# Normalisation on ScalarE for two attention layers, scores biased in PSUM, and a half as wide weight fold on GpSimd

### Which function is being tuned?

```python
x = x + tanh(g_xattn[0]) * L0_xattn(layernorm(x), ctx)      # 16 heads of 8, 77 keys
x = x + tanh(g_ffn[0])   * L0_ffn(layernorm(x))             # shared + top-1 of 8 experts
x = x + tanh(g_xattn[1]) * L1_xattn(ctx, layernorm(x))      # + relative bias[h, q, k], mask
x = x + tanh(g_ffn[1])   * L1_ffn(layernorm(x))             # shared + top-1 of 8 experts
x = x + tanh(g_xattn[2]) * L2_xattn(layernorm(x), ctx)      # 16 heads of 64, mask per query
x = x + tanh(g_ffn[2])   * L2_ffn(layernorm(x))             # butterfly, below
x = x + tanh(g_xattn[3]) * L3_xattn(layernorm(x), ctx)      # rope
x = x + tanh(g_ffn[3])   * L3_ffn(layernorm(x))             # top-2 of 16 experts

def layernorm(x):
    return (x - mean(x)) / sqrt(var(x) + 1e-5)

def L1_scores(q, k):
    return where(mask, einsum('bqhd,bkhd->bhqk', q, k) + bias, -1e9)   # then softmax

def L2_ffn(x):
    h = x @ W_exp + b_exp                          # 128 -> 512
    h = gelu(butterfly(h, up_weights) + up_bias)   # 9 stages of 2x2 mixes, linear
    h = butterfly(h, down_weights)
    return h @ W_con + b_con + down_bias
```

### What does the change do?

The change has three parts. (a) In attention 0 and 1 the tile is normalised by ScalarE as `rstd * x + minus_mean`, where GpSimd computes `minus_mean = -mean * rstd` once per phase; VectorE's normalisation stays in layers 2 and 3. (b) In layer 1 the bias is added to the scores in place, in PSUM; the maximum and the subtraction read PSUM. (c) The up fold works on 512 columns: the first feature of the normalised tile is set to 1, its weights are subtracted from the other rows (a normalised row sums to zero), and the bias takes row 0 of the weights, so the separate copies of the bias, their transposes and the ScalarE bias of the dense phase go.

```diff
-        up_fold = sb("up_fold", 2 * HID)
+        up_fold = sb("up_fold", HID)
...
-                        tr(bank(0, c * P, (c + 1) * P), down_T[:, c * P:(c + 1) * P], ident[:, :])
-                        last = tr(bank(1, c * P, (c + 1) * P), up_fold[:, HID + c * P:HID + (c + 1) * P], ident[:, :])
+                        last = tr(bank(0, c * P, (c + 1) * P), down_T[:, c * P:(c + 1) * P], ident[:, :])
...
+                def layer_norm(t, k):
+                    if t >= 2:
+                        act.wait_ge(s["xnT_psum"], z["xnT_psum"] + t - 1)
+                    run(xin[k][:, :], x[:, t * D:(t + 1) * D], ACT.Identity, scale=rstd[:, t:t + 1], bias=minus_mean[:, t:t + 1])\
+                        .then_inc(s["xn_ready"], 1)
+
+                if l < 2:
+                    layer_norm(0, 0)
+                    layer_norm(1, 1)
                 for t in range(2):
                     normalised(t, t)
                     queries(t, t)
+                if l < 2:
+                    layer_norm(2, 0)
...
                             if l != 2 and exists(t - 1, TILES):
                                 out_copy(t - 1)
+                            if l != 2 and exists(t + 3, TILES):
+                                layer_norm(t + 3, 1 - k)
...
-                        bias = {"bias": up_col[:, c:c + 1]} if kind == "dense" else {}
-                        run(hidT_all[0:cn, h:h + 512], bank(j % 2, parts=cn), FFN[l]["act"], **bias)\
+                        run(hidT_all[0:cn, h:h + 512], bank(j % 2, parts=cn), FFN[l]["act"])\
...
+                    nc.vector.memset(xn_all[:, :].rearrange("p (t e) -> p t e", e=D)[:, :, 0:1], 1.0)
...
-                        tt(by_head(place), src, by_head(bias1_masked[t % 2][:, h * UW:(h + 1) * UW]), ALU.add)\
+                        tt(src, src, by_head(bias1_masked[t % 2][:, h * UW:(h + 1) * UW]), ALU.add)\
                             .then_inc(s["scores_prep"], 1)
                         dve.wait_ge(s["scores_prep"], z["scores_prep"] + u + 1)
-                        src = by_head(place)
                     nc.vector.reduce_max(row_max[p][:, :].rearrange("p (a h) -> p a h", a=2), src, AX.X).then_inc(s["row_max_done"], 1)
                     dve.wait_ge(s["row_max_done"], z["row_max_done"] + u + 1)
                     tt(by_head(place), src, over_keys(row_max[p][:, :]), ALU.subtract).then_inc(s["scores_shifted"], 1)
...
-                for t in range(2):
-                    normalised(t, t, True)
-                    if l == 3:
-                        rotate(t, t)
-                normalised(2, 0, False)
+                if l >= 2:
+                    for t in range(2):
+                        normalised(t, t, True)
+                        if l == 3:
+                            rotate(t, t)
+                    normalised(2, 0, False)
...
-                            if exists(t + 3, TILES):
+                            if l == 2 and exists(t + 3, TILES):
                                 normalised(t + 3, 1 - k, False)
...
                         if n == 0:
                             pool.wait_ge(s["bfly_loaded"], 16 * loads[0])
+                            link(tt(first, first, first_row, ALU.subtract))
+                            link(nc.gpsimd.tensor_copy(first[0:1, :], b_exp))
...
-                        return buf.rearrange("p (r n h s) -> p r n h s", r=2, h=2, s=st)[:, :, :, which, :]
+                        return buf.rearrange("p (n h s) -> p n h s", h=2, s=st)[:, :, which, :]
...
                     tt(temp(0), half(i, 0), weight(0), ALU.mult)
                     link(tt(temp(1), half(i, 1), weight(1), ALU.mult))
                     link(tt(half(o, a), temp(0), temp(1), ALU.add))
+                    if n == STAGES - 1 and a == 1:
+                        link(tt(up_fold[0:1, :], up_fold[0:1, :], up_bias, ALU.add))
...
                     link(tt(rstd[:, :], var_eps[:, :], minus_half[:, :], ALU.pow))
+                    link(tt(minus_mean[:, :], mean_var[:, :].rearrange("p (t c) -> p t c", c=2)[:, :, 0], rstd[:, :], ALU.mult))
+                    link(nc.gpsimd.tensor_scalar(minus_mean[:, :], minus_mean[:, :], -1.0, None, ALU.mult))
...
-                    link(tt(up_fold[:, HID:], up_fold[:, HID:], up_bias, ALU.add))
```

More of the change, by code:

```diff
@@ L138, in flamingo_kernel @@
         rstd = sb("rstd", TILES)
+        minus_mean = sb("minus_mean", TILES)
         var_eps = sb("var_eps", TILES)
@@ L161, in flamingo_kernel @@
         mask2_tile = [sb(f"mask2_tile{s}", SK, u8) for s in range(2)]
-        up_col = sb("up_col", 4)
         masked2 = sb("masked2", 1)
@@ L1226, in _ @@
                     run(down_fold[:, :], bank(0), ACT.Copy)
-                    run(up_col[:, :], bank(1).rearrange("p (c e) -> p c e", e=P)[:, :, 0], ACT.Copy)
                 phase_end(act, no + 1)
@@ L1250, in x_tile, with normalise @@
                 return x[:, ds(t * D, D)]
-            def normalise(t, k, out_tile=None, width=D):
-                return nc.vector.tensor_scalar(xin[k][:, 0:width] if out_tile is None else out_tile, x[:, t * D:t * D + width],
+            def normalise(t, out_tile, first=0, end=D):
+                return nc.vector.tensor_scalar(out_tile, x[:, t * D + first:t * D + end],
                                                mean_var[:, ds(2 * t, 1)], rstd[:, ds(t, 1)], ALU.subtract, ALU.mult)
@@ L1371, in normalised @@
                         dve.wait_ge(s["xnT_psum"], z["xnT_psum"] + t - 1)
-                    normalise(t, k, width=D - 1 if l == 2 else D).then_inc(s["xn_ready"], 1)
+                    end = D - 1 if l == 2 else D
+                    normalise(t, xin[k][:, 0:end], end=end).then_inc(s["xn_ready"], 1)
                 def shift(t, h, p, first_ones):
@@ L1522, in router_phase @@
                 for t in range(TILES):
-                    normalise(t, 0, xn_all[:, t * D:(t + 1) * D]).then_inc(s["xn_ready"], 1)
+                    first = 1 if l == 2 else 0
+                    normalise(t, xn_all[:, t * D + first:(t + 1) * D], first).then_inc(s["xn_ready"], 1)
                 if l == 2:
@@ L1757, in butterfly @@
                         link(tt(half(o, a), temp(0), temp(1), ALU.add))
-            up_bias = region_b[:, 8000:8512]
             def up_butterfly():
-                first, second = region_b[:, 2880:3904], region_b[:, 3904:4928]
-                temps = [region_b[:, 4928:5440], region_b[:, 5440:5952]]
+                first, second, first_row = (region_b[:, 2880 + k * HID:2880 + (k + 1) * HID] for k in range(3))
+                b_exp, up_bias = (region_b[0:1, 4416 + k * HID:4416 + (k + 1) * HID] for k in range(2))
+                temps = [region_b[:, 5440 + k * (HID // 2):5440 + (k + 1) * (HID // 2)] for k in range(2)]
                 w_sb = [region_b[:, 5952:6976], region_b[:, 6976:8000]]
-                sources = ((first[:, 0:HID], d["L2_ffn_W_exp"]), (first[:, HID:2 * HID], rows("L2_ffn_b_exp").to_broadcast([P, HID])),
-                           (up_bias, rows("L2_ffn_up_bias").to_broadcast([P, HID])))
+                sources = ((first, d["L2_ffn_W_exp"]), (first_row, d["L2_ffn_W_exp"][0:1, :].to_broadcast([P, HID])),
+                           (b_exp, rows("L2_ffn_b_exp")), (up_bias, rows("L2_ffn_up_bias")))
                 def load_weights(n):
@@ L1790, in half @@
                     def half(buf, which):
-                        return buf.rearrange("p (r n h s) -> p r n h s", r=2, h=2, s=st)[:, :, :, which, :]
+                        return buf.rearrange("p (n h s) -> p n h s", h=2, s=st)[:, :, which, :]
                     def weight(b):
-                        w = w_sb[n % 2].rearrange("p (r n s c) -> p r n s c", r=1, s=st, c=4)[:, :, :, :, 2 * a + b]
-                        return w.to_broadcast([P, 2, nb, st])
+                        return w_sb[n % 2].rearrange("p (n s c) -> p n s c", s=st, c=4)[:, :, :, 2 * a + b]
                     def temp(k):
-                        return temps[k].rearrange("p (r n s) -> p r n s", r=2, s=st)
+                        return temps[k].rearrange("p (n s) -> p n s", s=st)
                     tt(temp(0), half(i, 0), weight(0), ALU.mult)
```

### What did one profiled run look like?

How to read it: one execution, slowest core, us unless ns; L and a number is a source line. 1 busy time by engine, 2 the same in 40 slices (tenths; PEclk the granted TensorE clock), 3 DMA queues, 4 the chain that set the end, 5 groups by cost and what they waited for, 6 DMA issues and landing times. The chain is left out here.

```text
span 987.3 us, 16276 instructions
## 1 busy us (share of the span) xinstructions
PE 766.9 (78%) x4976; PEld 632.2 (64%) x4977; DVE 596.8 (60%) x1482; ACT 420.8 (43%) x1338; POOL 443.9 (45%) x553
## 2 busy tenths in 40 slices
PE   4999938799975888886599967999877799606950
PEld 3788825599844767674498646777745588506950
DVE  5789825256457899976244355777533477583524
ACT  4455513133323343433034315999932477203530
POOL 2699982589553333312600340455525012157155
PEclk9899977899997799997789989999979799857985
DMA  9941106233124000002111103100050100005642
GB/s 283 270 131 59 46 8 200 71 121 124 58 52 96 1 1 1 1 1 91 49 49 53 41 24 84 28 1 2 1 157 1 29 1 1 1 32 148 172 124 79
DMA packets 91974, 66.43 MB, mean 67 GB/s; under 512 B 21172, under 2 KB 82775, under 8 KB 91911
## 3 DMA queue, kind: packets, MB, share of 16 engines
q1 hardware_dynamic: 82500, 45.64, 16.8%
q0 software_dynamic: 7008, 18.88, 6.1%
q10 hardware_dynamic: 2402, 1.12, 0.4%
HBM read 46.28 MB, written 16.81 MB: 64 GB/s over the span
## 5 line engine op out<-in xcount | busy, mean ns | idle before, releaser
L713 PE MATMUL psum<-keys,qT 128*128 128x308 f32 x320 | 104.1, 454 | 3.1 <-DVE probs L1404 1.3
L1093 ACT ACTIVATE probsT<-psum 128x640 f32<-128x640 f32 x112 | 87.1, 777 | 38.4 <-PE psum L724 38.1
L1809 POOL DMA_INDIRECT xn_all<-sorted_out,pos x48 | 46.1, 961 | 110.8 <-DMA sorted_out<-y_out 77.9
L1656 DVE TENSOR_TENSOR hid<-hid,psum 128x256 f32<-128x256 f32 (+1 forms) x88 | 42.2, 503 | 86.0 <-ACT hid L1188 86.0
L960 PE MATMUL psum<-xnT,region_r 128*128 128x128 f32 (+1 forms) x672 | 88.4, 286 | 0.6 <-DVE region_r L1663 0.6
L960 PEld LDWEIGHTS psum<-xnT,region_r 128*128 128x128 f32 (+1 forms) x672 | 82.3, 196 | 2.1 <-issue 0.8
L1920 POOL DMA_INDIRECT sorted_in<-xn_all,pos x64 | 62.3, 973 | 42.9 <-DVE pos L1563 24.4
L1869 POOL TENSOR_TENSOR region_a<-region_c,region_a 128x1232 f32<-128x1232 f32 x16 | 41.3, 2582 | 83.1 <-DVE probs L1398 40.0
L1087 ACT ACTIVATE probs<-psum,row_max 128x77 f32<-128x77 f32 x256 | 72.4, 457 | 3.1 <-DVE row_max L1390 3.1
L713 PEld LDWEIGHTS psum<-keys,qT 128*128 128x128 f32 x320 | 59.4, 206 | 18.9 <-issue 6.5
L1188 ACT ACTIVATE hid<-psum 128x256 f32<-128x256 f32 (+1 forms) x88 | 37.0, 448 | 80.1 <-PE psum L960 80.1
(11 more groups left out here) (251 smaller groups left out, 2003.9 us busy)
## 6 DMA issues: line engine op xcount, KB each, us to landing
region_b<-in_L_ffn_up_weights POOLq DMA_DIRECT2D x9, 512.0 KB, 4.1
region_c<-in_L_ffn_down_weights POOLq DMA_DIRECT2D x9, 512.0 KB, 4.3
region_a<-in_L_ffn_W SPq DMA_DIRECT2D x2, 2048.0 KB
sorted_in<-y_out SPq DMA_DIRECT2D x2, 2048.0 KB, 13.6
region_c<-sorted_in SPq DMA_DIRECT2D x16, 256.0 KB, 3.1
sorted_out<-region_c SPq DMA_DIRECT2D x16, 256.0 KB, 2.4
xin<-sorted_in SPq DMA_DIRECT2D x48, 64.0 KB, 1.8
sorted_out<-y_out SPq DMA_DIRECT2D x48, 64.0 KB, 1.6
```

Source lines behind the costliest of these rows:

```text
L713: last = mm(o, q[:, :], keys[:, at_k:at_k + UW // 2], start=True, stop=True)
L1093: run(probsT[k][:, :], psum[:, TRANSPOSED:TRANSPOSED + TW], ACT.Copy).then_inc(s["probsT_sbuf"], 1)
L1656: last = tt(hid[k][0:parts, a:b], hid[k][0:parts, a:b], bank(2 + k, a, b, parts=parts), ALU.mult)
L1809: pool.indirect_dma_start((keys if c else xn_all)[:, t * D:(t + 1) * D], None, sorted_out[l][c], bass.IndirectOffsetOnAxis(ap=pos[c][:, t: ...
```

### What were the times without the change?

| | value |
|---|---|
| median of 3 runs | 984.13 us |
| profiled execution | 989.2 us, span 987.3 us |
| mean granted TensorE clock | 0.893 of full speed |
| TensorE busy | 766.9 us (78%) |
| VectorE busy | 596.8 us (60%) |
| ScalarE busy | 420.8 us (43%) |
| GpSimd busy | 443.9 us (45%) |

### What was expected?

The prediction took TensorE to bound the body of attention 0, with GpSimd outliving it, and VectorE to bound attention 1, with TensorE the limit afterwards. Its terms were 984 - 16 - 22 + 1 = 947 us, range 938 to 959.

### What happened to the run time?

Run time went down by 3.3%.

The changed kernel takes 952.42 us (median of 4 runs, 949.18 to 954.74) against 984.99 us for the kernel before, measured beside it. The ratio is 0.9667, 95% interval 0.9632 to 0.9702. The forecast was 947 us with a range of 938 to 959.

What follows compares the result with a forecast made beforehand.

Steps and rivals of the forecast that it cites:

- The end of attention 0: First layer: GpSimd outlives the tiles; the half-width fold ends the stage near 131, saving some 14 us, 16 with the body.
- the saving in the body: Attention 0, tiles before the end: VectorE losing its normalisations, which share the time with GpSimd's operations, may give 2 us.
- Attention 1: Second layer: biased scores in PSUM end the subtraction's 1.66 us stretch; a tile falls from 7.72 to 6.3 us, saving 22 us.
- What was given back: Two short GpSimd operations for minus the mean, about 0.6 us per wait, and a little on ScalarE: 1 us lost.
- ScalarE's part: Normalisation moved from VectorE to ScalarE: perhaps 2 us in attention 0's body, 0.3 us off VectorE in an attention 1 tile.

### Why was the forecast right?

**The main cause.** Most of the gain, 21 us of 33, comes from attention 1, where the subtraction of the row maximum now reads its large operand from PSUM. With both of its inputs in SBUF it did not get going while GpSimd ran its addition of mask and bias: 2.46 us instead of 0.80, once a tile, on the engine that bounded the stage. With the biased scores put back into SBUF and nothing else changed, the kernel took 975.9 us (ratio to the kernel before 0.9879, against 0.9667 for the full change). With GpSimd's addition cut to 1.38 us in that same form (it then leaves out the bias of half of the heads) the subtraction took 1.25 us and the kernel 959.6 us, so the length of GpSimd's operation sets the loss, and not the place of the operands as such. The Trainium skill, "SBUF — State Buffer", section "Who interferes with whom", says that a VectorE instruction with two SBUF inputs contends with a GpSimd instruction that reads SBUF, and that the contention is an exclusive lock, in which the order of issue decides who blocks. By that rule the traces agree: the end of the subtraction follows GpSimd's end by 0.64 and 0.65 us, and the maximum, with one input, stays at 0.80 us.

**The end of attention 0.** The forecast said that GpSimd outlives the tiles there and that a fold at half width would move the router's start from 145.47 to about 131, with 2 us more from the body: 16 us. The router started at 132.79, 12.7 us earlier. The cause was right: with the fold at full width again, and nothing else changed, the router started at 145.99 and the kernel took 966.4 us (ratio 0.9763). The size was too large. From the first to the last subtraction of the stage 2.7 us were saved (28.91 to 122.7 became 30.30 to 121.4), but the first one came 1.4 us later. The forecast had put the saving in the body down to VectorE's losing its normalisations. That step failed: with the normalisation back on VectorE and nothing else changed, the body took no longer (27.95 to 118.6, 90.6 us, against 91.1), and the router started at 130.38, 2.4 us earlier than with it on ScalarE. Only beside the fold at full width did the move shorten the body, by 1.3 us (93.8 before, 92.5 with the full width put back); the narrower fold shortened it by 1.4 us with the normalisation on ScalarE and by 3.2 with it on VectorE. These are single profiles, and TensorE's granted clock at the start of the stage differs among them. And from the update of the last tile but one to the router it took 132.79 - 126.62 = 6.2 us, where the forecast had 2 to 4: the last tile's projection, update, statistics and deviation follow one another.

**Attention 1.** The forecast was that VectorE would need 5.8 us a tile, that TensorE with 6.1 us would become the limit, and that 7.72 would become 6.3: 22 us. Measured are 6.20 us a tile, and the stage from its first to its last addition of the bias shrank from 118.6 us (314.17 to 432.76) to 95.8 us (297.76 to 393.53): 22.8 us. This term was right in cause and size.

**What the forecast did not count.** The start of attention 1, from the router of layer 0 to the first addition of the bias, gained 3.7 us: three normalisations stood beside GpSimd's first additions and are now on ScalarE. The timelines of the kernel before and after:

```profile
304.33 5.52 DVE L1253 TENSOR_SCALAR xin<-x,mean_var,rstd 128x128 f32<-128x128 f32 x3
314.17 0.80 DVE L1398 TENSOR_TENSOR probs<-psum,region_a 128x616 f32<-128x616 f32 x1 [4.32 <-PE psum L713]
```

```profile
297.76 0.81 DVE L1410 TENSOR_TENSOR psum<-psum,region_a 128x616 f32<-128x616 f32 x1 [6.31 <-PE psum L713]
```

The first addition of the bias moved by 314.17 - 297.76 = 16.4 us, 3.7 more than the router of layer 0. With the normalisation back on VectorE the stretch took 168.8 us (130.38 to 299.21), as before the change (168.7), against 165.0 with it on ScalarE, so this gain is the normalisation's.

**What was given back.** The forecast had 1 us for it. The traces show 4.8. The two short GpSimd operations for minus the mean put 0.6 us before the router of layer 1. Then TensorE ran that router at a lower granted clock. The windows of the kernel before and of the kernel after, from the router's start to its logits:

```profile
447.00:457.00 10.00, 9.06 (x49) 7.53 (x50) 4.82 (x19) 3.67 (x5) 0.34 (x1) 0.67 0.69 212
```

```profile
409.00:421.00 12.00, 11.63 (x49) 10.17 (x50) 4.74 (x19) 3.67 (x5) 0.00 (x0) 0.50 0.62 186
```

The same 49 records are spread over more time at a granted clock of 0.50 (1.2 GHz) than at a mean of 0.67, and from the normalisation to the copy of the logits it takes 11.4 us (408.87 to 420.26) instead of 8.9 (447.45 to 456.30). Both costs come with minus the mean: in the four profiles with its two GpSimd operations the last update of `x` lies 6.2 us ahead of that router, which then runs at 0.50 and takes 11.4 us up to the copy; in the two without, it lies 5.5 us ahead, and the router runs at a mean of 0.69 and takes 8.9 and 8.4 us. One of these is the kernel before, the other the run with the normalisation back on VectorE:

```profile
408.07:417.00 8.93, 8.43 (x49) 7.07 (x50) 4.66 (x18) 3.67 (x5) 0.00 (x0) 0.69 0.71 220
```

The remaining 1.7 us lie behind that router (531.0 us before, 532.6 after) and have no cause that a run shows. Together: 12.7 + 3.7 + 22.8 - 0.6 - 2.5 - 1.7 = 34.4 us, the difference of the two spans. So the forecast came close in part by luck: it had 3.3 us too much for attention 0 and 3.8 too little for what was given back, and the 3.7 us that it did not count made up for one of them.

**ScalarE's part.** Moving the normalisation to ScalarE is worth nothing measurable once the other two parts are there: with it back on VectorE the kernel took 954.85 us (ratio 0.9668 against 0.9667). By the two profiles it gains 3.9 us ahead of attention 1, and it loses 2.4 us by the end of attention 0 and 3.6 us around the router of layer 1 (0.6 before it starts, 3.0 in it); in the steady part of both stages TensorE is the limit with or without it. The forecast had credited it with up to 2 us in attention 0 and 0.3 us a tile in attention 1. It should count more where VectorE bounds the stage, though no run isolates that: with the biased scores in SBUF, a tile took 7.46 us with the normalisation on ScalarE and 7.72 in the kernel before, with it on VectorE.

**What stays open.** Why the first subtraction of attention 0 comes 1.4 us later than before is settled in part. It comes with the move of the normalisation: 30.30 to 30.9 in the four profiles that have it, 27.95 and 28.91 in the two that don't. Most of the delay is there before the first tile is normalised: 20 records of TensorE's value matmuls take 3.90 to 4.03 us in those four and 2.50 in the other two, at the time of GpSimd's two operations for minus the mean. Why these matmuls are slow no run shows; the granted clock of that stretch (15.5 to 18 us) reads 1.00 in three of the four and 0.54 in the fourth. In the same way the lower clock in the router of layer 1 goes with the 0.6 us longer wait for minus the mean in all six profiles. It isn't the four transposes of the bias that the narrow fold saves: with the fold at full width they are back, and the clock is 0.50 all the same. That the wait itself lowers the clock is not shown.

### What carries over to other kernels?

When VectorE bounds a stage and one of its operations is sometimes three times as long as its twin, look at what GpSimd does at that moment: where both inputs of VectorE's operation lay in SBUF, it waited out the rest of GpSimd's, and moving one of the two inputs to PSUM removed that at no cost here. Moving the normalisation off VectorE saved that engine work and the kernel nothing (0.9668 against 0.9667): what such a move adds ahead of each phase on another engine has to be counted too. An engine that does background work between tiles has to end before the tiles do, so compare its busy share with the stage's length before it is given that work. And once two engines are within some per cent of each other, the next saving on the one that is slightly faster is worth nothing.

### What did the runs show of the hardware that was not expected?

The block goes the other way too. In the kernel after, the GpSimd operation that negates 128 x 16 values takes 0.27 us at 408.49, and 1.45 us at 16.30, beside a VectorE product with two SBUF inputs that had started 0.11 us before it and ended 0.13 us before it did:

```profile
16.19 1.43 DVE L1355 TENSOR_TENSOR keys<-kT,heads 128x1232 f32<-128x1232 f32 x1
16.30 1.45 POOL L1846 TENSOR_SCALAR minus_mean<-minus_mean 128x16 f32<-128x16 f32 x1
```

```profile
408.49 0.27 POOL L1846 TENSOR_SCALAR minus_mean<-minus_mean 128x16 f32<-128x16 f32 x1
```
